# Last step of a diffusion-transformer block: order of the second scores, the second norm's scaling and shift, and where the output bias is added

## The edit

All of it lies in the last step. `scores(1)` moves behind all four `values`; the probability transposes move one `ff1` unit later; `ff1`, `gelus`, `take_pt`, `att_high` and the splits of gelu are put in another order. On VectorE the normalised rows and the scaling of the MLP input of step 14 move into the work on the scores of tile 0. In the end part, the second tile's transposes of the second norm follow one unit of `ff2` and no longer two, VectorE's `mlp_biased` moves behind the second tile's normalisation, and the second tile's shift is added by VectorE in place of GpSimd. The output bias: before, `y = (dense + b2) * gate2 + x2`; after, `x2 + gate2 * b2` is made ahead of the last product and then `y = dense * gate2 + x2`. A semaphore of the identity matrix at the program's start is merged into another one (not shown).

```diff
@@ -592,12 +592,12 @@
                 values(1, this, LAST_BANK)
                 rows2_transposed(prev, LAST_BANK)
                 values(2, this, LAST_BANK)
+                values(3, this, LAST_BANK)
                 scores(1, this)
-                values(3, this, LAST_BANK)
+                ff1(0, prev, LAST_BANK)
                 transpose_probs(0, 0, this)
-                ff1(0, prev, LAST_BANK)
+                ff1(1, prev, LAST_BANK)
                 transpose_probs(0, 1, this)
-                ff1(1, prev, LAST_BANK)
                 attend(0, this)
                 transpose_probs(1, 0, this)
                 ff1(2, prev, LAST_BANK)
@@ -610,10 +610,10 @@
                 ff2(0, prev, LAST_BANK)
                 transposed(xn2, END_BANK["ln2t"], xn2_made, ln2t_done, this, range(0, 1))
                 drained[END_BANK["ln2t"]] = (scaled2, this.made)
-                ff2(1, prev, LAST_BANK, range(0, 2))
+                ff2(1, prev, LAST_BANK, range(0, 1))
                 transposed(xn2, END_BANK["ln2t"], xn2_made, ln2t_done, this, range(1, 2))
                 drained[END_BANK["ln2t"]] = (scaled2, this.made + 1)
-                ff2(1, prev, LAST_BANK, range(2, 4))
+                ff2(1, prev, LAST_BANK, range(1, 4))
                 for u in range(4):
                     ff1(u, this, END_BANK, this.made + 1)
                 for units in (range(0, 3), range(3, 4)):
...
@@ -791,25 +791,25 @@
                 exp(0, 0, this)
                 take_v(1, this, LAST_BANK)
                 exp(0, 1, this)
+                high_part(h2_hi, h2, h2_made, h2_hi_made, prev.made)
                 take_v(2, this, LAST_BANK)
-                high_part(h2_hi, h2, h2_made, h2_hi_made, prev.made)
                 take_v(3, this, LAST_BANK)
                 exp(1, 0, this)
                 take_pt(0, 0, this)
                 exp(1, 1, this)
                 take_pt(0, 1, this)
                 gelus(0, prev, LAST_BANK)
-                gelus(1, prev, LAST_BANK)
+                take_pt(1, 0, this)
                 att_high(0, 0, this)
                 att_high(0, 1, this)
-                take_pt(1, 0, this)
+                gelus(1, prev, LAST_BANK)
+                take_pt(1, 1, this)
                 gelus(2, prev, LAST_BANK)
-                take_pt(1, 1, this)
-                gelus(3, prev, LAST_BANK)
                 att_high(1, 0, this)
                 att_high(1, 1, this)
-                for t in range(TILES):
-                    high_part(h2_hi, h2, h2_made, h2_hi_made, this.made + t, slice(t * P, (t + 1) * P))
+                gelus(3, prev, LAST_BANK)
+                high_part(h2_hi, h2, h2_made, h2_hi_made, this.made, slice(0, P))
+                high_part(h2_hi, h2, last_shifted, h2_hi_made, 1, slice(P, 2 * P))
                 for u in range(4):
                     gelus(u, this, END_BANK)
 
@@ -1091,29 +1091,28 @@
                 prev, this, _ = turns(dve, STEPS - 1)
                 count_halves(dve, STEPS - 1, this)
                 ln2_stats(1, prev)
-                ln2_rows(1, prev)
                 maxima(0, 0, this)
                 subtract(0, 0, this)
+                ln2_rows(1, prev)
                 maxima(0, 1, this)
+                scale2(STEPS - 2, prev, LAST_BANK)
                 subtract(0, 1, this)
-                scale2(STEPS - 2, prev, LAST_BANK)
                 sums(0, 0, this)
+                h2_low(prev)
                 sums(0, 1, this)
-                maxima(1, 0, this)
-                subtract(1, 0, this)
-                h2_low(prev)
-                maxima(1, 1, this)
-                subtract(1, 1, this)
+                for half in range(2):
+                    maxima(1, half, this)
+                    subtract(1, half, this)
                 sums(1, 0, this)
                 sums(1, 1, this)
                 split_gelu(0, prev)
-                split_gelu(1, prev)
                 att_low(0, 0, this)
                 att_low(0, 1, this)
+                split_gelu(1, prev)
                 split_gelu(2, prev)
-                split_gelu(3, prev)
                 att_low(1, 0, this)
                 att_low(1, 1, this)
+                split_gelu(3, prev)
                 project_biased(0, this, LAST_BANK)
                 ln2_stats(0, this, x2_last)
                 project_biased(1, this, LAST_BANK)
@@ -1123,19 +1122,34 @@
                 gated_sum(1, o_buf, o_biased, gate1, o_gated, x_res, x2_last, x2_made, this)
                 ln2_rows(0, this, x2_last)
                 ln2_stats(1, this, x2_last)
-                mlp_biased(0, prev, 16 * (STEPS - 1), LAST_BANK)
                 scale_last(0, this)
                 ln2_rows(1, this, x2_last)
+                mlp_biased(0, prev, 16 * (STEPS - 1), LAST_BANK)
                 scale_last(1, this)
+                dve.wait_ge(scaled2, this.made + 1)
+                h2_b = h2[:, :, P:].rearrange("p c (b k) -> p c b k", k=SEQ)
+                shift_b = mod_t[:, SH2, :, BATCH - 2:].unsqueeze(3).to_broadcast([P, DC, 2, SEQ])
+                nc.vector.tensor_tensor(h2_b, h2_b, shift_b, ALU.add).then_inc(last_shifted, 1)
                 for t in range(TILES):
                     low_part(h2_lo, h2, h2_hi, h2_hi_made, h2_lo_made, this.made + t, slice(t * P, (t + 1) * P))
                 mlp_biased(1, prev, 16 * (STEPS - 1), LAST_BANK)
                 for u in range(4):
                     split_gelu(u, this)
-                mlp_biased(0, this, 16 * STEPS, END_BANK)
-                mlp_biased(1, this, 16 * STEPS, END_BANK)
+
                 dve.wait_ge(gate2_in, 32 * STEPS)
-                gated_sum(1, y_buf, y_biased, gate2, y_gated, x2_last, y_buf, y_made, this)
+                for t in range(TILES):
+                    dve.wait_ge(x2_made[t], this.made)
+                    nc.vector.tensor_tensor(o_buf[:, t, :], gate2[:, t, :], b2_bc[:, :], ALU.mult).then_inc(o_gated[t], 1)
+                for t in range(TILES):
+                    dve.wait_ge(o_gated[t], this.made + 1)
+                    nc.vector.tensor_tensor(x2_last[:, t, :], x2_last[:, t, :], o_buf[:, t, :], ALU.add).then_inc(x2_made[t], 1)
+                dve.wait_ge(stored, 16 * STEPS)
+                for t in range(TILES):
+                    dve.wait_ge(ff2_done[t], this.made)
+                    nc.vector.tensor_tensor(y_buf[:, t, :], dense[END_BANK[f"ff2_{t}"]][:, 0, :], gate2[:, t, :], ALU.mult).then_inc(y_gated[t], 1)
+                dve.wait_ge(y_gated[1], this.made)
+                dve.wait_ge(x2_made[1], this.made + 1)
+                nc.vector.tensor_tensor(y_buf[:, 1, :], y_buf[:, 1, :], x2_last[:, 1, :], ALU.add).then_inc(y_made[1], 1)
 
 
             dve.wait_ge(c_exp_made, 1)
@@ -1285,20 +1299,20 @@
                 attention_sum(0, this, x2_last)
                 for t in range(TILES):
                     ln2_root(t, this)
-                for t in range(TILES):
-                    shift(SH2, h2, scaled2, h2_made, STEPS - 1, this.made + t, range(t, t + 1))
+                shift(SH2, h2, scaled2, h2_made, STEPS - 1, this.made, range(0, 1))
                 pool.wait_ge(gate2_in, 32 * (STEPS - 1))
                 for t in range(TILES):
                     mlp_sum(t, prev)
-                pool.wait_ge(gate2_in, 32 * STEPS)
-                mlp_sum(0, this, x2_last)
+                pool.wait_ge(y_gated[0], this.made)
+                pool.wait_ge(x2_made[0], this.made + 1)
+                nc.gpsimd.tensor_tensor(y_buf[:, 0, :], y_buf[:, 0, :], x2_last[:, 0, :], ALU.add).then_inc(y_made[0], 1)
...
```

More of the change, by code:

```diff
@@ L191, in dit_block_kernel @@
         stage_in, small_in, w_hi_made, w_lo_made = sems("stage_in", 3), sems("small_in", 3), sem("w_hi_made"), sem("w_lo_made")
-        filled, ident_made = sem("filled"), sem("ident_made")
+        filled = sem("filled")
         c_exp_made, silu_step, c_t_done = sem("c_exp_made"), sem("silu_step"), sem("c_t_done")
@@ L216, in dit_block_kernel @@
         var1_made, rstd1_made, var2_made, rstd2_made = sem("var1_made"), sem("rstd1_made"), sems("var2_made", 2), sems("rstd2_made", 2)
-        norm_made, h1_made, h2_made = sems("norm_made", 4), sem("h1_made"), sem("h2_made")
+        norm_made, h1_made, h2_made, last_shifted = sems("norm_made", 4), sem("h1_made"), sem("h2_made"), sem("last_shifted")
         o_gated, x2_made, y_gated, y_made = sems("o_gated", 2), sems("x2_made", 2), sems("y_gated", 2), sems("y_made", 2)
@@ L621, in last_step @@
                         ff2(t, this, END_BANK, units)
-            pe.wait_ge(ident_made, 1)
+            pe.wait_ge(filled, 4)
             pe.wait_ge(cond_in, 16)
@@ L1300, in _ @@
             nc.gpsimd.affine_select(out=ident[:, :], in_=ident[:, :], compare_op=ALU.not_equal, fill=1.0,
-                                    base=0, pattern=[[-1, P]], channel_multiplier=1).then_inc(ident_made, 1)
+                                    base=0, pattern=[[-1, P]], channel_multiplier=1).then_inc(filled, 1)
             first = Turn(1, 0)
```

## What the kernel has to compute

```python
mod = silu(c) @ W_mod + b_mod
sh_msa, sc_msa, g_msa, sh_mlp, sc_mlp, g_mlp = split(mod, 6)
x = x + g_msa * attention(layernorm(x) * (1 + sc_msa) + sh_msa, W_qkv, W_out, b_out)   # 16 heads of 64
x = x + g_mlp * (gelu(h @ W1 + b1) @ W2 + b2)    # h = layernorm(x) * (1 + sc_mlp) + sh_mlp; MLP width 1024
```

## Where the time went without the edit

| | |
|---|---|
| time, median of 3 runs | 670.46 us (669.2 to 671.0) |
| the profiled execution | 671.68 us, its span 669.9 us |
| TensorE busy, of the span | 650.8 us, 97% |
| VectorE, ScalarE, GpSimd busy | 455.2, 311.3, 244.5 us |
| 618 to 654 us: TensorE, VectorE busy | 32.96 and 29.59 of 36 us |
| 654 to 670 us: TensorE, VectorE busy | 11.64 and 6.67 of 16 us |
| row maximum of one half of the scores (VectorE, L859) | 0.68 us |
| subtraction of it (VectorE, L864) | 0.69 us |
| granted TensorE clock, mean of the profiled execution | 0.996 |

### Its profile

One profiled execution on the slowest core, in us unless ns is written; L12 is line 12 of the kernel. 1 busy time (PEld: TensorE's weight loads), 2 busy tenths in 40 slices (PEclk: granted clock), 3 DMA queues, 4 the chain that ended last, 5 costly groups with the idle time before them and its releaser, 6 DMA issues.

```text
span 669.9 us, 20551 instructions
## 1 busy us (share of the span) xinstructions
PE 650.8 (97%) x8462; PEld 618.2 (92%) x8462; DVE 455.2 (68%) x892; ACT 311.3 (46%) x553; POOL 244.5 (36%) x327
## 2 busy tenths in 40 slices
PE   5989999999999999999999999999999999999997
PEld 5779999999999999999999999999999999999796
DVE  4584684948668494866849577594957759495664
ACT  3464643636254363635446263444626345461632
POOL 2032433343343334425333442434334343433422
PEclk9989999999999999999999999999999999999999
DMA  8543143241424324152342414334241433415101
GB/s 263 166 135 86 34 143 96 101 103 70 130 66 137 98 94 110 63 128 76 129 106 94 110 63 119 85 125 110 83 120 54 123 89 125 108 66 138 34 1 48
DMA packets 98850, 67.46 MB, mean 101 GB/s; under 512 B 55056, under 2 KB 93392, under 8 KB 98832
## 3 DMA queue, kind: packets, MB, share of 16 engines
q1 hardware_dynamic: 98832, 67.21, 34.2%
HBM read 44.25 MB, written 22.94 MB: 100 GB/s over the span
## 4 chain that ended last, share of the span: by engine, by line
PE 93%; DVE 3%; DMA 1%; ACT 1%; POOL 1%; SPq 1%; issue 1%; DVEq 0%; POOLq 0%
PE dense L382 81%; PE scores L382 5%; PE att L382 3%; PE probs_t_ps L382 2%; PE dense L424 1%; DMA qk<-in_L_cond_W_mod_dram 1%; DVE probs L864 1%; DVE row_max L859 0%; PE probs_t_ps L467 0%; DVE h_lo L931 0%; SPq L313 0%; ACT qk L669 0%; ACT gelu L704 0%; POOL o_buf L1223 0%; POOL x L1225 0%
## 5 line engine op out<-in xcount | busy, mean ns | idle before, releaser
L382 PE MATMUL dense<-h_hi,wqkv_hi 128*128 128x256 f32 x512 | 149.6, 292 | 3.1 <-ACT qk L669 2.1
L382 PE MATMUL dense<-h_hi,wqkv_lo 128*128 128x256 f32 x512 | 146.2, 285 | 0.0
L382 PE MATMUL dense<-h_lo,wqkv_hi 128*128 128x256 f32 x512 | 146.1, 285 | 0.0
L669 ACT ACTIVATE qk<-dense 128x512 f32<-128x512 f32 x128 | 75.8, 593 | 128.9 <-PE dense L382 126.0
L382 PEld LDWEIGHTS dense<-h_hi,wqkv_hi 128*128 128x128 f32 x512 | 99.6, 195 | 5.6 <-ACT qk L669 2.7
L382 PEld LDWEIGHTS dense<-h_lo,wqkv_hi 128*128 128x128 f32 x512 | 99.4, 194 | 0.0
L382 PEld LDWEIGHTS dense<-h_hi,wqkv_lo 128*128 128x128 f32 x512 | 99.4, 194 | 0.0
L1209 POOL TENSOR_TENSOR probs<-probs,row_inv 128x512 f32<-128x512 f32 x64 | 74.8, 1189 | 62.1 <-DVE row_inv L872 62.1
L382 PE MATMUL dense<-h_hi,w_hi 128*128 128x256 f32 x256 | 72.8, 284 | 1.9 <-DVE h_lo L931 1.9
L382 PE MATMUL dense<-w_hi,g_hi 128*128 128x256 f32 x256 | 74.0, 289 | 0.0
L382 PE MATMUL dense<-wout_hi,att_hi 128*128 128x256 f32 x256 | 72.5, 283 | 0.0
(11 more groups left out here) (113 smaller groups left out, 1608.6 us busy)
## 6 DMA issues: line engine op xcount, KB each, us to landing
probs_t<-turned_rows SPq DMA_DIRECT2D x112, 128.0 KB, 2.8
gate<-gate_rows SPq DMA_DIRECT2D x64, 128.0 KB, 3.1
turned_rows<-xn SPq DMA_DIRECT2D x14, 512.0 KB, 2.7
turned_rows<-probs SPq DMA_DIRECT2D x14, 512.0 KB, 2.7
x_ln<-in_x_dram SPq DMA_DIRECT2D x18, 256.0 KB, 3.0
x_res<-in_x_dram SPq DMA_DIRECT2D x16, 256.0 KB, 2.7
features<-x_ln SPq DMA_DIRECT2D x60, 64.0 KB, 1.8
h<-features SPq DMA_DIRECT2D x60, 64.0 KB, 2.5
```

Of the source, the lines that this page charges most:

```text
L382: return nc.tensor.matmul(ps, a, b, start=start, stop=stop)
L669: nc.scalar.activation(dst, src, ACT.Copy).then_inc(made, 1)
```

## On the chip

About level: a run takes 0.38% less time than it did.

After the change the kernel takes 667.40 us (median of 6 runs, 665.93 to 667.88); the kernel before took 669.59 us in its 6 runs of the same comparison. The ratio is 0.9962, with a 95% interval of 0.9948 to 0.9976: faster by 0.38%, about 2.5 us (1.6 to 3.5); the two medians lie 2.2 us apart. The profiled execution after took 667.88 us, its span is 666.1 us.

The account below looks back on a forecast made before the run. TensorE was taken to bound the kernel, last step included, except for a few waits and the tail. First part 0.9, end part 0.5 and tail 0.8 us won sum to 2.2, giving 668.3 us; expected range 667.2 to 669.8 us.

Parts of the forecast that it names:

- the end part: Last step, second tile's transposes: reached 0.7 us earlier, new wait of about 0.5, other wait of 1.0 covered; net 0.5 us.
- the first part: Start of the last step: waits of 0.6, 0.9 and 0.5 us go, 0.4 and 0.6 to 0.7 come; net 0.9 us won.
- the tail: Behind the last product: a multiply and an add replace bias add, multiply and add, with less GpSimd work beside; 0.8 us won.
- That TensorE bounds the last step and only waits and tail can be won: Last step: no product added or removed, so only TensorE's 3.0 us of waits and the tail can be won.
- net 0.9 us won: First part of the last step: TensorE's waits that go less the two that come, 0.9 us won.
- with scores(1) behind all values the 0.6 goes: First part of the last step: moving the second scores behind all values removes TensorE's 0.6 us wait for them.
- The new wait for the second tile's rows: End part: TensorE reaches the second tile's transposes earlier, but rows are done only at 650.8; about 0.5 us of waiting.
- a shift of 0.4 us on VectorE: End part: with the longer rest of ff2, this shift covers the other wait, 1.0 us before.
- The sum: Whole kernel: first part 0.9, end part 0.5 and tail 0.8 us give 2.2 us won, so 668.3 us.
- The other side, a first part that loses 2.6 us on ScalarE and VectorE: Attend and ff1 wait for exp, copies and gelu; 1.3 us still won behind, end about 671.8 us; chance of slower 0.05.
- the edge of 0.3%: Whole kernel: 668.3 us lies at the edge between faster (chance 0.55) and within 0.3% (0.40).

Follow-up runs that it names:

- the run with the first part alone: Kernel before with only the new orders of TensorE, ScalarE and VectorE down to step 14's last `split_gelu`, end part and tail unchanged: 668.24 us, ratio 0.9971.

## Afterwards

### Why the prediction was right in direction and too small in the first part

**The measured outcome and its main cause.** The kernel is faster by 0.38% (0.24 to 0.52%). The last step is 2.78 us shorter in the trace: 1.44 us between its first scores and its second attend, 0.40 in the end part up to the last ff1, 0.94 from there on, all of it behind the last product. The main cause is VectorE's and ScalarE's new order in the first of these stretches, worth 1.02 us: the scaling and the low part of the MLP input of step 14 are made before the second tile's score work, so TensorE no longer stands for them. With the new VectorE and ScalarE order and TensorE's old one, this stretch was 17.84 us long, against 18.86 before and 17.42 with all of the change. With VectorE's score work put back into its old order and all else new, TensorE waited 2.20 us for the low part, the stretch took 21.37 us (1.5 us of it because the granted clock fell to 0.50 behind the wait), and the kernel 669.69 us, the same as before. The other 0.42 us of the stretch come from TensorE transposing the probabilities one ff1 unit later. The second cause, nearly as large, is the tail, with the bias add gone from behind the last product and a shorter last add: 0.94 us.

**That TensorE bounds the last step and only waits and tail can be won.** This held. The number of matrix products is the same (8462), TensorE's waits in the last step fell from 3.0 to 1.5 us, and the time behind its last product fell from 4.26 to 3.31 us of span.

**The first part: forecast 0.9 us won, measured 1.44.** This is the step that failed: the term "net 0.9 us won" counts only TensorE's idle time and puts the rest at nothing. The waits themselves came out as forecast: 0.63, 0.92 and 0.49 us went, 0.33 came for the normalised rows (forecast 0.4), 0.78 for the copy ahead of attend (0.6 to 0.7), and 0.13 at the first ff1 (not forecast). That is 0.8 us net. The other 0.64 us of the 1.44 are not idle time. Idle time is not all that a stop of TensorE costs. In a stream one 128x256 product follows the other in 0.12 us while each lasts 0.28, so the last one ahead of a stop has 0.16 us that nothing covers; ahead of a stop behind transposes it was 0.25 to 0.28 (a group of four takes 0.35 us from start to start in the stream, and 0.60 to 0.63 where TensorE then stands). The Trainium skill, "TensorE: Matmul & The Clock Gate", section "Step-by-step: what each phase is for", describes it: the draining of one product overlaps the filling of the array for the next, and a single product cannot hide it. The trace agrees, 0.28 us long at 0.12 us apart. Counting the three stops that went and the three that came, about 0.3 us of the missing 0.6 is such lost overlap. The rest lies mostly in which kind of work follows which: an ff1 unit ahead of attend took 1.61 us, ahead of transposes 1.52; the last values ahead of transposes took 1.62, ahead of the scores 1.45. The 0.64 us are measured. Their split is only read from the lengths of the pieces, with product ends that the profile models, and no run isolates it.

One of its reasons, "with scores(1) behind all values the 0.6 goes", names a move that was not needed. With the second scores put back between the third and the fourth values and all else new, the stretch was 17.42 us long, the same to the hundredth: VectorE now takes the first tile's score work before the normalised rows, and is done when TensorE comes. The move would have ended this wait too: with VectorE's old order and the scores behind all values, TensorE did not wait for them, but stood 0.37 us for ScalarE's copy of the values instead. The part of TensorE's order that counts is the other one, the transposes one ff1 unit later: 0.42 us.

**The end part: forecast 0.5 us, measured 0.40.** The new wait for the second tile's rows was 0.22 us, not 0.5, since the bias add no longer stands ahead of them; but the wait for the low part did not vanish, 0.15 us stayed. The reason given, a shift of 0.4 us on VectorE, carries only a quarter: the shift alone on the kernel before won 0.10 us, as GpSimd's add for the output of step 14 then ran beside VectorE's first low part, which took 0.96 us in place of 0.41. The other 0.30 us belong to the earlier transposes and to the bias add put behind the rows; which of the two won them stays open.

**The tail: forecast 0.8 us, measured 0.94.** The reason given held. The bias add (0.42 us and its handover) is gone from behind the last product, and the last add takes 0.42 us in place of 0.83. With the tail alone the kernel took 668.82 us, ratio 0.9981 (0.9971 to 0.9992), and the last stretch was 15.08 us long against 16.00.

**The sum.** 2.2 us were forecast, 2.78 are seen in the last step, and 2.5 (1.6 to 3.5) in the times. All of the gap to the trace is in the first part (0.54) and the tail (0.14), less 0.1 in the end part. The other mis-sized term is the start: the predicted time, 668.3 us, started from a median of three runs, 670.46; six runs gave 669.59 and 25 later ones 669.99. Against 669.59 the predicted time is only 1.3 us less, half of the 2.5 measured. The same sum from those gives 667.4 to 667.8, against 667.40 measured. Nearly all of the 0.9 us between the predicted and the measured time is the start, 0.87 us too high against the six runs. The change was placed at the edge of 0.3%; it came out at 0.38%, and its interval (0.24 to 0.52%) lies on both sides of that edge.

**The other side, a first part that loses 2.6 us on ScalarE and VectorE.** It did not come with this order, but the run with VectorE's old order shows that it is near: one low part behind two operations too many made the first stretch 3.95 us longer than with the new order (21.37 against 17.42, 1.5 us of it by the lower clock), and all 2.5 us were gone.

### What to carry to other kernels

Where one engine's stream bounds a stage, ask of each of its waits which operation on the feeding engine stands ahead of the one waited for, and move that: here the new order on VectorE and ScalarE won 1.0 us and the place of the waiting scores nothing. Price a stop of TensorE as its idle time plus the overlap it breaks (0.16 to 0.28 us by the lengths here), and compare two profiles from a common event close to the change, for the spans differed by 1 us before anything changed had run. Work moved off GpSimd frees GpSimd too, and what it then does beside VectorE has to be in the sum.

### What the runs showed of the hardware that I had not expected

**VectorE beside GpSimd.** The low part of 128x512 took 0.68 us with GpSimd idle and 1.28 us while GpSimd multiplied the probabilities. The first row is from the run with VectorE's old order (GpSimd's last operation ahead of it ended at 628.63), the two others are from the kernel after:

```profile
628.90 0.68 DVE L931 TENSOR_TENSOR h_lo<-h,h_hi 128x512 fp32r<-128x512 f32 x1
```
```profile
625.72 1.04 POOL L1223 TENSOR_TENSOR probs<-probs,row_inv 128x512 f32<-128x512 f32 x1 [0.38 <-DVE row_inv L872]
...
626.03 1.28 DVE L931 TENSOR_TENSOR h_lo<-h,h_hi 128x512 fp32r<-128x512 f32 x1 [0.39 <-ACT h_hi L673]
```

GpSimd's multiply ends at 626.76, 0.73 us into the low part that began at 626.03, and VectorE needs 0.55 us more. The old tail has the same: an add of 0.83 us from 666.67 beside GpSimd's add from 666.41 to 667.22, and 0.42 us in the new tail, where GpSimd's begins earlier and ends 0.12 us into it. The Trainium skill, "SBUF — State Buffer", section "SBUF: two separate sides", says that VectorE with two SBUF inputs and a GpSimd operation that reads SBUF take a shared pair of ports in turns, and that the later one blocks for the whole instruction. The trace agrees roughly: 0.73 us of overlap made the low part 0.60 us longer. So part of the tail's gain is that the two adds no longer overlap for long: 0.41 us by the two durations. No run isolates it from the missing bias add.

**The granted clock after a wait.** With VectorE's old order, a stand of 2.20 us, with TensorE busy for 1.53 of the 3.70 us around it, was followed by some 3.4 us at the lower clock level (granted 0.50), which cost 1.5 us more. The waits of 0.15 to 1.0 us in the last step of the kernels before and after left the clock at 1.00 there. Shorter waits are not always harmless, though. At 42 to 46 us both of these kernels have three waits close together (0.75, 0.78 and 1.01 us before), and in both profiled executions the clock fell behind them. The rows are first the kernel before, then the run with the first part alone, which has the same three waits (stretch, its length; busy us of TensorE, its weight loads, VectorE, ScalarE and GpSimd, each with its instructions; granted clock; DMA share, GB/s):

```profile
44.00:46.00 2.00, 1.15 (x64) 1.01 (x64) 1.97 (x6) 1.68 (x5) 0.00 (x0) 1.00 0.38 139
46.00:48.00 2.00, 1.84 (x10) 1.87 (x11) 1.93 (x6) 1.42 (x3) 1.08 (x2) 0.61 0.39 131
48.00:50.00 2.00, 2.00 (x12) 2.00 (x11) 2.00 (x4) 1.12 (x2) 1.42 (x1) 0.54 0.14 37
```
```profile
46.00:48.00 2.00, 1.00 (x8) 1.04 (x9) 1.97 (x6) 2.00 (x5) 0.24 (x1) 1.00 0.31 98
48.00:50.00 2.00, 2.00 (x19) 2.00 (x18) 1.97 (x5) 1.15 (x3) 2.00 (x2) 1.00 0.19 67
```

So the same waits lower the clock in one execution and not in another. Of 25 executions of the kernel before, 8 show a mean granted clock of 0.996 and a median of 670.93 us, the other 17 one of 0.999 or 1.000 and 669.80 us. Of the ten with VectorE's old order, five show 1.000 and took 669.05 to 669.65 us, the other five 0.995 to 0.997 and 669.73 to 672.52. In the one of these that was profiled the clock fell in the last step; where it fell in the other four, no trace shows. A change that lengthens one wait in a stream can therefore cost more than the wait.
